# Five edits at the stage borders of a fused four-layer kernel, and gate matmuls that wait for the activation alone

**Profile.** The page is one execution under the profiler, slowest core; times in us unless marked ns, Lnnn a source line. Parts: engine busy times, 40 slices in busy tenths (PEclk is TensorE's granted clock), DMA queues, the critical chain, the costliest instruction groups (busy, mean ns, idle before and its releaser), DMA issues.

```text
span 342.7 us, 10142 instructions
## 1 busy us (share of the span) xinstructions
PE 333.8 (97%) x2490; PEld 303.0 (88%) x2490; DVE 273.9 (80%) x795; ACT 243.6 (71%) x563; POOL 199.7 (58%) x566
## 2 busy tenths in 40 slices
PE   7899999999999999999999999999999999999996
PEld 5588778889999999999999999999999999996774
DVE  5857959956779888888898888888869999985554
ACT  5556646576677777777777777775688888857773
POOL 6466547687237777777777777774365553007620
PEclk9999999999999999999999999999999999999999
DMA  7999000040000000000000000001730000000113
GB/s 248 410 425 430 24 0 3 0 99 0 2 3 0 2 0 0 0 0 0 0 0 0 0 0 0 0 0 44 162 77 0 1 2 0 0 0 4 63 64 122
DMA packets 7219, 18.71 MB, mean 55 GB/s; under 512 B 3850, under 2 KB 4234, under 8 KB 6666
## 3 DMA queue, kind: packets, MB, share of 16 engines
q1 hardware_dynamic: 6908, 18.05, 15.3%
q10 hardware_dynamic: 288, 0.39, 0.4%
HBM read 15.52 MB, written 2.92 MB: 54 GB/s over the span
## 4 chain that ended last, share of the span: by engine, by line
PE 91%; DVE 2%; issue 1%; ACT 0%; DVEq 0%; ACTq 0%
PE ps L1335 16%; PE ps L1282 10%; PE ps L1325 9%; PE ps L1326 9%; PE ps L1327 9%; PE ps L1289 5%; PE ps L1213 4%; PE ps L1215 4%; PE ps L1214 4%; PE ps L1305 3%; PE ps L1434 2%; PE ps L1244 2%; PE ps L1377 2%; PE ps L1239 2%; PE ps L1238 2%; PE ps L1316 2%
## 5 line engine op out<-in xcount | busy, mean ns | idle before, releaser
L1335 PE MATMUL ps<-hid_buf,slot_down 128*128 128x256 f32 x256 | 75.8, 379 | 0.0
L981 DVE TENSOR_TENSOR hid_buf<-ps,act_buf 128x256 f32<-128x256 f32 x142 | 56.3, 413 | 24.0 <-ACT act_buf L595 23.2
L595 ACT ACTIVATE act_buf<-ps 128x256 f32<-128x256 f32 x142 | 50.7, 378 | 15.6 <-PE ps L1327 7.8
L1325 PE MATMUL ps<-x_hi,shared_hi 128*128 128x256 f32 x128 | 48.0, 375 | 0.0
L1325 PE MATMUL ps<-x_hi,slot_hi 128*128 128x256 f32 x128 | 47.5, 371 | 0.4 <-DVE slot_lo L975 0.4
L1003 DVE SCALAR_TENSOR_TENSOR x<-ps,w_skill,x 128x32 f32 x256 | 45.4, 235 | 0.4 <-PE ps L1335 0.4
L435 POOL COPY slot_x<-arena 128x32 f32 x196 | 45.3, 279 | 0.0
L445 POOL TENSOR_TENSOR x_lo<-slot_x,x_hi 128x256 fp32r<-128x256 f32 x32 | 23.9, 747 | 36.6 <-ACT x_hi L576 36.6
L1282 PE MATMUL ps<-late,slots 128*128 (+1 forms) x304 | 41.7, 281 | 0.3 <-DVE late L1077 0.3
L492 POOL COPY late<-x (+1 forms) x148 | 25.4, 217 | 24.9 <-issue 15.8
L1335 PEld LDWEIGHTS ps<-hid_buf,slot_down 128*128 128x128 f32 x256 | 39.7, 189 | 0.2
(11 more groups left out here) (224 smaller groups left out, 887.2 us busy)
## 6 DMA issues: line engine op xcount, KB each, us to landing
skill_gu<-in_skill_gate_up_dram SPq DMA_DIRECT2D x1, 4096.0 KB, 17.0
l_w<-in_l_dram SPq DMA_DIRECT2D x1, 3092.0 KB, 28.6
skill_gu<-masked_weight SPq DMA_DIRECT2D x6, 384.0 KB
arena<-in_x_dram SPq DMA_DIRECT2D x8, 256.0 KB, 5.3
arena<-in_skill_down_dram SPq DMA_DIRECT2D x1, 2048.0 KB, 22.0
out_dram<-l_w SPq DMA_DIRECT2D x7, 256.0 KB, 2.0
masked_weight<-arena SPq DMA_DIRECT2D x1, 768.0 KB, 5.1
arena<-in_l_dram SPq DMA_DIRECT2D x1, 576.0 KB, 7.7
```

The lines of the kernel that those rows point to most:

```text
L595: nc.scalar.activation(act_buf[:, q, :], ps[:, G_BANK + q, 0:UNIT], ACT.Gelu_apprx_tanh).then_inc(act_done, 1)
L981: V.tensor_tensor(hid_buf[:, q, :], ps[:, G_BANK + q, UNIT:2 * UNIT], act_buf[:, q, :], ALU.mult).then_inc(hid_ready, 1)
L1325: T.matmul(y, slot_hi[j][:, w], slot_x_hi[j], start=True, stop=False)
L1335: T.matmul(ps[:, Y_BANK + 1 - j, 0:KC], slot_dn[j][:, bass.ts(c, D)], hid_buf[:, c, :], start=c == 0, stop=c == C0 - 1).then_inc(dn_done, 1)
```

**Starting point.**

| | before |
|---|---|
| median of 3 runs | 345.65 us |
| the profiled execution, its time / its span | 344.38 / 342.7 us |
| TensorE busy, whole span | 333.8 us (97%) |
| VectorE / ScalarE / GpSimd busy | 273.9 / 243.6 / 199.7 us |
| TensorE busy in 0-8, 8-20, 20-60 us | 8.00-us window: 5.63; 12.00: 10.37; 40.00: 39.91 |
| TensorE busy in 82-108, 244-250, 300-310 us | 25.60 of 26; 5.75 of 6; 9.06 of 10 |
| TensorE busy in 120-200 us | 80.00 of 80 |
| granted TensorE clock | 1.00 in every window |

**Task.**

```python
x = x + moe(x)      # L0: top-2 of 8 experts by cond, gelu(x Wg) * (x Wu), then Wd, weighted; plus a shared expert
x = x + opcode(x)   # L1: expert = argmax(cond): silu(x Wup + bup) * (x Wgate + bgate), then Wdown + bdown
x = x + blend(x)    # L2: per sample W_b = sum_g cond[b, g] * (weight[g] * mask); x W_b + bias
x = x + lora(x)     # L3: x Wbase + b, plus 2 * B (cond * (A x))
```

**Patch.**

- Shared units: the gate matmuls wait for the gelu of two units before; VectorE's product of two units before is waited for only ahead of the up matmuls. ScalarE's gelu takes over that wait.
- Router: the temporaries `cand` and `rest` move from SBUF to a PSUM bank.
- The rest (`slot_lo`) of the up half of the first full skill tile is made by GpSimd, after its last `gather_half`, and no longer by VectorE.
- ScalarE fills all four L1 weight slots: two inside the last skill tile, two after it. VectorE filled two of them before.
- The first L1 gather (four copies) is shared, two copies each, by VectorE and ScalarE.
- The split of L3's weights moves on VectorE from the start of L1 to the last shared tile.
- ScalarE copies the last two of 32 banks of combined weights out of PSUM; VectorE copied them before.

```diff
@@ -202,7 +202,7 @@
         expert_m = temp(E)
         max1, max2, diff, expd, den = (temp(1) for _ in range(5))
         idx, chosen = temp(2), temp(2)
-        cand, flip, rest, prod = (temp(E) for _ in range(4))
+        flip, prod = temp(E), temp(E)
         iota_ps = ps[:, M_BANK, 0:NE * BT]
         banked = [2 * P + B]
@@ -212,6 +212,7 @@
             assert banked[0] <= BANK
             return v if dt == F32 else v.bitcast(dt)
+        cand, rest = in_bank(E), in_bank(E)
         onehot, smaller = temp(2 * E), temp(2 * E)
         w12 = temp(2)
         count_sb = temp(4 * E)
@@ -275,7 +276,8 @@
         hi_filled = sem("hi_filled")
         gate_filled = sem("gate_filled")
         up_filled = sem("up_filled")
-        up_filled_dve = sem("up_filled_dve")
+        first_up_filled = sem("first_up_filled")
+        second_up_filled = sem("second_up_filled")
         tile_x_rounded = sem("tile_x_rounded")
         tile_x_split = sem("tile_x_split")
         dn_filled = sem("dn_filled")
@@ -286,9 +288,9 @@
         half_dn_filled = sem("half_dn_filled")
         first_filled = sem("first_filled")
         l1_filled = sem("l1_filled")
-        l1_filled_dve = sem("l1_filled_dve")
         wbot_done = sem("wbot_done")
         wbot_free = sem("wbot_free")
+        last_wbot_copied = sem("last_wbot_copied")
         l3_rounded = sem("l3_rounded")
         l3_split = sem("l3_split")
         x3_rounded = sem("x3_rounded")
@@ -477,6 +479,10 @@
             gather_x(0, tile_cols(pool, 0)).then_inc(x_filled, 1)
             for h in range(GR, NH):
                 gather_half(h)
+            expert, = tile_experts(pool, 0, 1)
+            pool.wait_ge(hi_filled, 1)
+            nc.gpsimd.tensor_tensor(slot_lo[0][:, up], skill_gu[:, bass.ds(expert, 1), up], slot_hi[0][:, up].bitcast(F32),
+                                    ALU.subtract).then_inc(first_up_filled, 1)
             split_tile_x(0, 0)
             gather_x(1, tile_cols(pool, 1)).then_inc(x_filled, 1)
             next_tile(1, 1, first=True)
@@ -536,6 +542,8 @@
             def gelu_shared(s, j):
                 act.wait_ge(gu_done, 2 * s + 1)
+                if s >= 2:
+                    act.wait_ge(hid_ready, 2 * s - 2)
                 nc.scalar.activation(wide_act[:, j, :], ps[:, G_BANK + 2 * j, :],
                                      ACT.Gelu_apprx_tanh).then_inc(act_done, 2)
@@ -609,6 +617,9 @@
                     if u == 10:
                         round_tile_x(0, 0)
+            def fill_l1(q, expert):
+                nc.scalar.activation(slot_l1[q], l1_w[:, bass.ds(expert, 1), 0:L1_S], ACT.Copy).then_inc(l1_filled, 1)
+
             def tile_skill(t, j, first=False, fill=True, gather=True):
                 experts = tile_experts(act, t, 2 if fill else 1)
@@ -620,6 +631,8 @@
                     fill_hi(1 - j, experts[1])
                 for c in range(C0):
                     gelu(C0 * t + (U_K + c), c)
+                    if not fill and c < 2:
+                        fill_l1(c, experts_l1[c])
                     if c == 2 and gather:
                         place = t * BK + (2 * BK + BX)
@@ -641,11 +654,9 @@
                 for j in range(2):
                     tile_skill(2 * i + j, j)
             tile_skill(NF - 2, 0, gather=False)
+            experts_l1 = tile_experts(act, NS, 4)
+            act.wait_ge(l1_loaded, 16)
             tile_skill(NF - 1, 1, fill=False, gather=False)
-
-
-            def fill_l1(q, expert):
-                nc.scalar.activation(slot_l1[q], l1_w[:, bass.ds(expert, 1), 0:L1_S], ACT.Copy).then_inc(l1_filled, 1)
             def silu(t, q):
                 act.wait_ge(gu_done, t + (U_L1 + 1))
@@ -659,6 +670,11 @@
                 experts = tile_experts(act, t + (NS + 2), fills)
                 for j in range(4):
                     silu(t + j, (2 + j) % 4)
+                    if j >= fills:
+                        act.wait_ge(wbot_done, WB_N - 3 + j)
+                        nc.scalar.activation(wbot[:, :, 4 * (WB_N - 4 + j):4 * (WB_N - 3 + j)],
+                                             ps[:, M_BANK + j % 2, :].rearrange("p (o i) -> p i o", o=4),
+                                             ACT.Copy).then_inc(last_wbot_copied, 1)
                     if j < fills:
                         act.wait_ge(dn_done, t + (U_L1 - 1 + j))
                         fill_l1(j, experts[j])
@@ -666,11 +682,14 @@
             nc.scalar.activation(table_scratch[:], ident[:, 0:1], ACT.Silu)
-            experts = tile_experts(act, NS, 2)
-            act.wait_ge(gu_done, U_L1)
-            act.wait_ge(l1_loaded, 16)
-            fill_l1(0, experts[0])
-            fill_l1(1, experts[1])
+            cols_l1 = load_regs(act, cols_of[0:1, QK + BT // 2:QK + BT], (NB - 1) * S)
+            act.wait_ge(dn_done, U_L1)
+            fill_l1(2, experts_l1[2])
+            fill_l1(3, experts_l1[3])
+            act.wait_ge(tile_out, T_L1)
+            for m in range(BT // 2, BT):
+                ins = nc.scalar.activation(x2_tiles[:, bass.ts(m, S)], x1[:, bass.ds(cols_l1[m - BT // 2], S)], ACT.Copy)
+            ins.then_inc(first_filled, 1)
             for t in range(2):
                 silu(t, t)
@@ -1017,7 +1036,7 @@
                         dve.wait_ge(hi_filled, t + 2)
                         split_half(1 - j, gate, expert).then_inc(gate_filled, 1)
                     if c == 1 and first:
-                        split_half(1 - j, slice(I, GU), expert).then_inc(up_filled_dve, 1)
+                        split_half(1 - j, slice(I, GU), expert).then_inc(second_up_filled, 1)
                         out_half(NH - 1)
                     if c == 1 and not first:
                         cols = tile_cols(dve, t - 1)
@@ -1049,13 +1068,20 @@
                     if u == 10:
                         dve.wait_ge(hi_filled, 1)
                         split_half(0, gate, expert).then_inc(gate_filled, 1)
-                    if u == 12:
-                        split_half(0, slice(I, GU), expert).then_inc(up_filled_dve, 1)
             dve.wait_ge(skills_loaded, 32)
             for c in range(C0):
                 work_shared(SH_T - 1, 1, c, last=True)
+                if c == 0:
+                    dve.wait_ge(small_loaded, 16)
+                    V.tensor_tensor(l3_t[:, 0, :], l3_t[:, 0, :], ident[:], ALU.add).then_inc(wbot_free, 2)
+                if c == 1:
+                    dve.wait_ge(wbot_free, 2)
+                    V.tensor_copy(l3_hi[:], l3_t).then_inc(l3_rounded, 1)
+                if c == 2:
+                    dve.wait_ge(l3_rounded, 1)
+                    V.tensor_tensor(l3_lo[:], l3_t, l3_hi[:].bitcast(F32), ALU.subtract).then_inc(l3_split, 1)
             dve.wait_ge(pads_cleared, 2)
             for h in range(2):
                 fill_half_dn(h)
@@ -1066,28 +1092,16 @@
                 for j in range(2):
                     tile_skill(2 * i + j, j)
             tile_skill(NF - 2, 0)
-            cols_last, cols_l1 = tile_cols(dve, NF - 1), tile_cols_l1(dve, 0)
-            experts_l1 = tile_experts(dve, NS + 2, 2)
+            cols_last = tile_cols(dve, NF - 1)
+            cols_l1 = load_regs(dve, cols_of[0:1, QK:QK + BT // 2], (NB - 1) * S)
             tile_skill(NF - 1, 1, fill=False)
             for half in range(2):
                 out_skill(NF - 1, 1, cols_last, half)
             dve.wait_ge(tile_out, T_L1)
-            for m in range(BT):
+            for m in range(BT // 2):
                 ins = V.tensor_copy(x2_tiles[:, bass.ts(m, S)], x1[:, bass.ds(cols_l1[m], S)])
             ins.then_inc(first_filled, 1)
-
-            dve.wait_ge(l1_loaded, 16)
-            for q in range(2, 4):
-                V.tensor_copy(slot_l1[q], l1_w[:, bass.ds(experts_l1[q - 2], 1), 0:L1_S]).then_inc(l1_filled_dve, 1)
-
-
-            dve.wait_ge(small_loaded, 16)
-            V.tensor_tensor(l3_t[:, 0, :], l3_t[:, 0, :], ident[:], ALU.add).then_inc(wbot_free, 2)
-            dve.wait_ge(wbot_free, 2)
-            V.tensor_copy(l3_hi[:], l3_t).then_inc(l3_rounded, 1)
-            dve.wait_ge(l3_rounded, 1)
-            V.tensor_tensor(l3_lo[:], l3_t, l3_hi[:].bitcast(F32), ALU.subtract).then_inc(l3_split, 1)
             def hidden_l1(t, q):
@@ -1118,7 +1132,7 @@
                 for j in range(4):
                     out_l1(t + (j - 2), j, experts[j])
                     hidden_l1(t + j, (2 + j) % 4)
-                    if n is not None:
+                    if n is not None and n + j < WB_N - 2:
                         copy_wbot(n + j, j)
             for t in range(2):
@@ -1247,12 +1261,13 @@
             def unit_shared(s):
                 t, c = divmod(s, C0)
-                pe.wait_ge(hid_ready, 2 * s - 2)
+                pe.wait_ge(act_done, 2 * s - 2)
                 if c == 0:
                     pe.wait_ge(x_split, t + 1)
                 gate_or_up(ps[:, G_BANK + 2 * (c % 2), :], c * P, t % 2)
                 if s >= 3:
                     down_shared_lo(s - 3)
```

(11 more changed lines are left out.)

**Outcome.** The kernel now needs 0.71% less time.

The kernel takes 343.26 us (median of 7 runs, 342.01 to 343.43) where the kernel before takes 345.60 us (median of 7 in the same comparison, 344.35 to 345.70): 0.9929 of the time, with a 95% interval of 0.9908 to 0.9950. The profiled execution took 342.01 us with a span of 340.3 us; the one of before belongs to the same group.

What follows compares the result with a forecast made beforehand. The prediction took TensorE to bound the kernel, so only its waits could be won. Its terms summed as 1.3 + 0.2 + 0.5 + 0.4 + 0.2 = 2.6 us, giving 343.0 us, range 341.9 to 344.2.

Steps and rivals of the forecast that it cites:

- faster as the likely side: Whole kernel: faster by over 0.2% with chance 0.93, within 0.2% 0.05, slower 0.02.
- TensorE is the bound, and only its waits can be won: Whole kernel: TensorE busy 333.8 of 342.7 us, clock granted in full; only its waits at the places touched can be won.
- 1.3 us at the long wait ahead of the fifth shared unit: Shared stage: of TensorE's 1.4 us wait for VectorE's product, relaxed gate wait and PSUM temporaries win 1.3 us.
- 0.2 us ahead of the third: Shared stage, ahead of unit 2 counted from 0: a shorter gap of the same kind gives 0.2 us.
- The part that the forecast took as a guess: Choice of second expert: the 1.25 us operation and GpSimd's split collide in SBUF; PSUM operands should escape some of it.
- The part that it counted: Long shared wait: gates waiting for gelu alone put three gate matmuls and one down into the gap, 0.9 us.
- Stalls between 20 and 60 us, 0.5 us: Shared stage, where table making delays VectorE's products: stalls of tenths give 0.5 us, together with a 0.2 us wait.
- The first full skill tile, 0.4 us, of which the second may take a little back: GpSimd has the up half ready early, saving TensorE's 0.40 us wait; VectorE's next up half may take back a tenth.
- The start of L1, 0.2 us: Start of L1: four copies of 0.58 us in all stand on the path; two copies each save about 0.2 us.
- its case for a slower kernel: ScalarE's waits and fills and VectorE's denser last shared tile hand TensorE new waits: 346.5 us; chance of slower 0.02.
- Taking slot fills and L3's split off VectorE at the start of L1 gives nothing: Start of L1: this work leaves VectorE when TensorE did not wait for it; nothing won.
- The last weight copies, 0 to 0.1 us: Last two weight copies leave a VectorE chain whose end the last down product sets: 0 to 0.1 us.

**Why the prediction was right on the time, and which of its terms missed.**

The forecast was 343.0 us (341.9 to 344.2) with faster as the likely side; 343.26 us was measured, against 345.60. The main cause of the gain is the shared stage. There the kernel before lost 1.4 us in one wait for a VectorE product, and part of that was an operation on 128x8 that took 1.25 us beside a GpSimd split. With the two edits of that stage alone, the gate matmuls' relaxed wait and two small temporaries in PSUM, the last matmul came 1.70 us earlier, of the 2.41 us that the whole change gave in its trace. The wait alone gave 0.85 us by the end of the stage, the temporaries alone 0.86 us. In what follows, the lead is how much earlier the same matmul starts than in the trace of before.

- **TensorE is the bound, and only its waits can be won: right.** It is busy for 333.7 us after, 333.8 before, and its waits on VectorE and GpSimd at the places touched are gone.
- **1.3 us at the long wait ahead of the fifth shared unit and 0.2 us ahead of the third: the sum was right, the parts were not.** 1.51 us were won by 19 us: 0.49 us ahead of the third unit and 1.02 us net at the long wait. The part that the forecast took as a guess, the temporaries, held: the operation on 128x8 fell from 1.25 to 0.22 us once operands lay in PSUM, and with that edit alone the lead was 0.92 us. The part that it counted, 0.9 us for three gate matmuls and one of down moved into the wait, did not. With the relaxed wait alone 0.62 us were won by then, 0.50 of them ahead of the third unit. Two things were missed. The up matmul still waited for the same late product, so what TensorE had won earlier only made that wait longer: 1.04 us in all at this matmul. And the product was late for its other readers too: 0.4 us went back at a down matmul that waited for GpSimd's split of it, with this edit alone and in the changed kernel. That the sum came out is luck.
- **Stalls between 20 and 60 us, 0.5 us: mis-sized, and a loss behind them was missed.** The lead grew by 0.96 us, from 1.51 to 2.47 us. Then 0.74 us were lost between 57 and 65 us. Both come from the relaxed wait: with it alone 0.98 us were won and 0.75 us lost, with the temporaries alone neither. TensorE's new timing let a GpSimd split start 0.24 us ahead of a VectorE cast of 128x1024, which then took 1.78 us instead of 0.68 and made the next product late. With that cast moved one unit earlier in the changed kernel, the loss was 0.03 us and the time 341.2 to 341.4 us against 342.0 to 342.1. The Trainium skill, page "SBUF — State Buffer", section "Who interferes with whom", has issue order decide which of the two is blocked; the traces agree: started together, the cast took 0.68 us and the split 1.84; started later, the cast took 1.78 us and the split 1.46. The net of this stretch is 0.22 us, not 0.5, and the step that failed is that the gains of a relaxed wait were added up with the rest of the stage left as it was.
- **The first full skill tile, 0.4 us, of which the second may take a little back: right in kind, too small.** It gave 0.65 us: the forecast counted TensorE's idle time of 0.40 us, but from the matmuls before it to the tile's first it had been 1.02 us and became 0.36 with this edit alone. The second tile took 0.10 us back. Alone, the edit gave 0.65 us at the first full tile and 0.55 us at later ones.
- **The start of L1, 0.2 us: 0.12 us at its first matmul.** The shared gather gave what was forecast: it fell from 0.58 to 0.34 us. But ScalarE's two slot fills inside the last skill tile, which the forecast had only in its case for a slower kernel, held up its gelu, and the down products took 2.02 instead of 1.89 us.
- **Taking slot fills and L3's split off VectorE at the start of L1 gives nothing: 0.13 us.** The lead stayed 1.73 us through the last shared tile, which now holds the split, so the split costs nothing there. Within L1 the lead grew from 2.40 to 2.53 us by 257 us. VectorE's first product of L1 comes 1.85 us after L1's first matmul, where it came at 2.14 us behind L3's split; with the slot fills back on VectorE and the split away, it came at 1.86 us. L3's split was not moved alone.
- **The last weight copies, 0 to 0.1 us: nothing seen.** The lead is 2.53 us at L1's last down product. The warm-up matmuls behind it came 0.09 us earlier still, but L2's first matmuls wait for another VectorE result, and 0.04 us less was left after them, as in the kernel with the two shared edits alone. The copies weren't tried alone. In L2 and L3 together the lead fell from 2.53 to 2.41 us, which is open, and no more than two traces of equal code differ by.

So the total is near by luck as well as by the mechanism: against the forecast's terms the trace shows +0.29 us ahead of the third unit, -0.28 at the long wait, +0.46 in the tables, -0.74 behind them, +0.15 net at the full tiles, -0.08 at L1's start, +0.13 within L1 and -0.12 in L2 and L3, which makes 2.41 of the 2.6 us.

**What to carry to other kernels.**

Where one engine's in-order stream waits for the slower of two producers, put each wait just ahead of the instruction that needs it. What is won is bounded by the late result itself and by its other readers: gains ahead of it do not add up with those behind (0.50 us won ahead of one unit was inside the 1.04 us at the next wait, and 0.4 us of that went back). Small operations between two large ones are worth a look in the timeline: 1.25 us for 128x8 was a collision with another engine, and a place in PSUM ended it. After any gain on the bounding engine, look at what now starts in another order: here a shift of a quarter of a microsecond gave back 0.74 us, and moving one instruction by one unit got it back.

**What the runs showed of the hardware that was not expected.**

The times of most kernels here fall into two groups (344.35 to 344.41 and 345.60 to 345.70 us before, 342.01 to 342.11 and 343.26 to 343.43 us after), and the first matmuls set them apart. In a profiled execution of the slower group, that of the kernel before with the gate matmuls' relaxed wait alone, with the windows view first (PE, PEld, DVE, ACT and POOL busy, granted clock, DMA share, GB/s) and the timeline after it:

```profile
6.00:8.00 2.00, 2.00 (x5) 1.49 (x6) 1.96 (x3) 1.97 (x4) 1.55 (x2) 1.00 0.93 304
...
6.53 0.63 PE L1226 MATMUL ps<-x_hi,shared_lo 128*128 128x512 f32 x1
6.95 0.63 PE L1228 MATMUL ps<-x_lo,shared_hi 128*128 128x512 f32 x1
...
9.90 0.39 PE L1215 MATMUL ps<-x_hi,shared_hi 128*128 128x512 f32 x1
10.12 0.39 PE L1216 MATMUL ps<-x_hi,shared_lo 128*128 128x512 f32 x1
```

Matmuls of 512 columns start 0.42 to 0.43 us apart there, against 0.23 us from 9.90 us on, and last 0.63 us instead of 0.39. That is the rate of the lower of the clock's two levels (1.2 against 2.4 GHz), though the window's granted clock reads 1.00. TensorE had run the warm-up matmuls and then idled 0.53 us for its first input in this execution and 0.63 us in the changed kernel's, which began at the full rate, as did one that idled 0.55 us (with the temporaries alone). It costs 1.08 us at the matmul that starts at 8.82 us in the trace of before, close to the distance of the groups. The other profiled execution of a slower group (342.48 us, the changed kernel with the cast moved) began in the same way and lay 1.13 us behind there; the five of faster groups were within 0.07 us of each other. The kernel with the slot fills put back, whose times are scattered from 342.10 to 343.79 us, was profiled at 342.60 us: it began at the full rate and lost 0.50 us by 8.82 us in a wait for a weight split by GpSimd. The Trainium skill, page "TensorE: Matmul & The Clock Gate", section "Wait — 56ns, not 53.3ns?", puts back-to-back starts at 426.7 ns for 512 columns at 1.2 GHz; the starts here agree. Why some executions begin so was not tried.
